# One attention and FFN block: f32 scores and their transposes replaced by two products of bf16 parts

**Profiler page.** The page is one execution under the profiler, slowest core; times in us unless marked ns, Lnnn a source line. Parts: engine busy times, 40 slices in busy tenths (PEclk is TensorE's granted clock), DMA queues, the critical chain, the costliest instruction groups (busy, mean ns, idle before and its releaser), DMA issues.

```text
span 1639.6 us, 44338 instructions
## 1 busy us (share of the span) xinstructions
PE 1537.8 (94%) x14542; PEld 1260.9 (77%) x14542; DVE 1418.8 (87%) x3098; ACT 1236.8 (75%) x3017; POOL 1160.2 (71%) x1881
## 2 busy tenths in 40 slices
PE   3599999999999999999999999999999999999985
PEld 2578888788788878878888887888888788788863
DVE  5179998989999999998999999899999989989985
ACT  2287877887787878778787877877877887787862
POOL 6567777777777777777777777777777777777732
PEclk9799999999999999999999999999999999999997
DMA  3324444443443444445344444545445443443412
GB/s 118 110 85 126 124 120 123 116 138 110 118 133 111 130 116 133 117 117 133 107 130 120 118 132 114 131 112 126 124 112 134 116 138 108 121 129 111 124 51 42
DMA packets 251762, 191.78 MB, mean 117 GB/s; under 512 B 149776, under 2 KB 202128, under 8 KB 251536
## 3 DMA queue, kind: packets, MB, share of 16 engines
q1 hardware_dynamic: 250256, 188.81, 41.7%
q10 hardware_dynamic: 1280, 0.14, 0.1%
HBM read 37.88 MB, written 16.78 MB: 33 GB/s over the span
## 4 chain that ended last, share of the span: by engine, by line
PE 74%; DVE 14%; issue 4%; POOL 1%; ACT 1%; DMA 0%; POOLq 0%; DVEq 0%; ACTq 0%
PE psum L589 11%; PE psum L617 11%; PE psum L527 10%; PE psum L537 8%; PE psum L560 5%; PE psum L517 5%; PE psum L602 5%; PE psum L544 5%; PE psum L576 4%; DVE row_max L840 4%; PE psum L510 4%; PE psum L628 3%; DVE h L868 3%; DVE gu L864 3%; DVE st L929 2%
## 5 line engine op out<-in xcount | busy, mean ns | idle before, releaser
L726 ACT ACTIVATE prob_t<-psum 128x1024 f32<-128x1024 f32 x256 | 262.3, 1025 | 96.6 <-PE psum L527 96.6
L840 DVE TENSOR_REDUCE row_max<-psum 128x8 f32<-128x1024 f32 x256 | 311.8, 1218 | 21.9 <-PE psum L517 21.1
L719 ACT ACTIVATE s_low<-psum,row_max 128x128 f32<-128x128 f32 x1024 | 279.0, 392 | 1.5 <-DVE row_max L840 1.4
L527 PE MATMUL psum<-ident,s_low 128*128 128x128 f32 x2048 | 268.0, 274 | 7.8 <-ACT s_low L719 5.5
L734 ACT ACTIVATE th<-psum,sm 128x512 f32<-128x512 f32 x256 | 176.0, 688 | 98.6 <-PE psum L617 98.6
L527 PEld LDWEIGHTS psum<-ident,s_low 128*128 128x128 f32 x2048 | 228.3, 141 | 15.3 <-ACT s_low L719 6.1
L517 PE MATMUL psum<-k_stk,q_stk 128*128 128x256 f32 x1024 | 196.8, 314 | 0.0
L868 DVE TENSOR_TENSOR h<-gu,psum 128x512 f32<-128x512 f32 x256 | 175.9, 687 | 8.8
L864 DVE SCALAR_TENSOR_TENSOR gu<-th,psum 128x512 f32<-128x512 f32 x256 | 174.8, 683 | 6.7 <-ACT th L734 6.4
L617 PE MATMUL psum<-wg_t,xq_t 128*128 128x512 f16 x512 | 154.6, 384 | 12.9 <-DVE h L868 12.1
L517 PEld LDWEIGHTS psum<-k_stk,q_stk 128*128 128x128 f32 x1024 | 151.0, 190 | 16.7 <-issue 0.2
(11 more groups left out here) (120 smaller groups left out, 3509.5 us busy)
## 6 DMA issues: line engine op xcount, KB each, us to landing
k_stk<-k_t SPq DMA_DIRECT2D x384, 128.0 KB, 2.3
q_stk<-q_t SPq DMA_DIRECT2D x192, 256.0 KB, 2.8
c_in<-in_ctx SPq DMA_DIRECT2D x64, 256.0 KB
x_in<-in_x SPq DMA_DIRECT2D x64, 256.0 KB
out<-y SPq DMA_DIRECT2D x128, 128.0 KB
h_t<-hq SPq DMA_TRANSPOSE x128, 3.2
g_nat<-in_L_ffn_w_gate SPq DMA_DIRECT2D x1, 1024.0 KB, 8.0
g_nat<-in_L_ffn_w_up SPq DMA_DIRECT2D x1, 1024.0 KB, 10.4
```

Source lines behind the costliest of these rows:

```text
L527: last = nc.tensor.transpose(S_B[half][:, n * P:(n + 1) * P], s_low[:, HPC * half + n, :], ident[:, :])
L719: last = nc.scalar.activation(s_low[:, HPC + n, :], S_B[1][:, n * P:(n + 1) * P], ACT.Identity, bias=row_max[:, HPC + n:HPC + n + 1])
L726: nc.scalar.activation(prob_t[:, HPC * half:HPC * (half + 1), :].rearrange("p h k -> p (h k)"), S_B[half], ACT.Exp).then_inc(p_ok[half], 1)
L840: nc.vector.tensor_reduce(out=row_max[:, HPC * half:HPC * (half + 1)], in_=S_B[half].rearrange("p (h k) -> p h k", k=P), axis=AX.X, op=ALU ...
```

**Old kernel.**

| what | value |
|---|---|
| time before, median of 3 runs | 1643.72 us (1641.79 to 1643.86) |
| span of the profiled execution | 1639.6 us, 44338 instructions |
| PE (TensorE matmul) busy | 1537.8 us, 94% |
| PEld (weight loads, overlap PE) busy | 1260.9 us, 77% |
| DVE (VectorE) busy | 1418.8 us, 87% |
| ACT (ScalarE) busy | 1236.8 us, 75% |
| POOL (GpSimd) busy | 1160.2 us, 71% |
| time of DMA packets, share of 16 engines | 41.7% on the main queue |
| chain of waits that ended last | PE 74%, DVE 14%, issue 4% |
| mean granted TensorE clock | 0.985 |

**Reference program.**

```python
# x, ctx: (128 sequences, 128 tokens, 256); 16 heads of 16; f32
def mha(querys, keys, values, Wq, bq, Wk, bk, Wv, bv, Wo, bo):
    q, k, v = heads(querys @ Wq.T + bq), heads(keys @ Wk.T + bk), heads(values @ Wv.T + bv)
    scores = jnp.where(causal, einsum('bhqd,bhkd->bhqk', q, k) / sqrt(16), -inf)
    attn = einsum('bhqk,bhkd->bhqd', softmax(scores, axis=-1), v)
    return merge(attn) @ Wo.T + bo
x = x + tanh(g_xattn) * mha(layernorm(x), ctx, ctx, ...)
# ffn: activations quantised to 8 bits by row maximum, ternary weights, inner size 1024
x = x + tanh(g_ffn) * bitlinear(silu(bitlinear(n, w_gate)) * bitlinear(n, w_up), w_down)   # n = layernorm(x)
```

**Patch.** q and k are split into three bf16 parts instead of two f32r parts. Of eight partition rows for each head element, two sets of stacks are made: a rough one with three products of parts, from which the row maximum is taken in natural order, and a full one with six products, in which keys are the output partitions, so that the scores come out transposed. The negated maximum, split in two bf16 parts and transposed by one small matmul, goes by DMA into two rows of the full query stack, so that the second product subtracts it. The exp reads that product. The subtraction on ScalarE and VectorE and the f32 transposes on TensorE are gone; GpSimd and ScalarE split the parts and the maximum; the mask's rows of the stacks are filled by DMAs in the setup. The lists of steps of all engines are written anew (only the head of TensorE's is shown), the gate and up products signal apart, and the pipeline is walked over 71 rounds of a pair in place of 68.

```diff
-Q_STACK, K_STACK = (HI, LO, HI), (HI, HI, LO)
+Q_STACK, K_STACK = (0, 1, 0, 1, 2, 0), (0, 0, 1, 1, 0, 2)
+ROUGH = 3
...
-    PAIR_HD = 2 * HD
-    STEP = P // PAIR_HD
-    FREE = 3
+    STEP = P // HD
+    FULL = len(Q_STACK)
     RING = 4
-    HB = HEADS // (2 * DC)
+    KEYS_IN_ROWS = (STEP - ROUGH) * HD
+    MAX_ROWS = 2
+    QUERIES_IN_ROWS = (STEP - FULL) * HD - MAX_ROWS
+    FIRST_QUERY = P - 1 - QUERIES_IN_ROWS
+    MASK_COLS = FIRST_QUERY + FIRST_QUERY % 2
...
-        q_t = sb("q_t", [P, 2, DC, 2, P], F32R)
-        k_t = sb("k_t", [P, 2, DC, 2, P], F32R)
-        q_stk = [sb(f"q_stk{n}", [P, HB, DC, 2, P], F32R) for n in range(2)]
-        k_stk = [sb(f"k_stk{n}", [P, 2, HB, DC, 2, P], F32R) for n in range(2)]
+        q_t = sb("q_t", [P, 3, DC, 2, P], BF16)
+        k_t = sb("k_t", [P, 3, DC, 2, P], BF16)
+        q_all = [sb(f"q_all{n}", [P, HPC, DC, 2, P], BF16) for n in range(2)]
+        k_all = [sb(f"k_all{n}", [P, HPC, DC, 2, P], BF16) for n in range(2)]
+        q_rough = [sb(f"q_rough{n}", [P, HPC, DC, 2, P], BF16) for n in range(2)]
+        k_rough = [sb(f"k_rough{n}", [P, HPC, DC, 2, P], BF16) for n in range(2)]
+        mx = sb("mx", [P, MAX_ROWS, HPC, DC], BF16)
+        m_rows = sb("m_rows", [MAX_ROWS * HEADS, P], BF16)
...
+                def fill(dst, src):
+                    heads = HPC * DC * 2
+                    sp.dma_start(dst.rearrange("r x c s t -> r (x c s) t"),
+                                 src.unsqueeze(1).to_broadcast((src.shape[0], heads, P))).then_inc(rows_in, 16)
+
+                sp.wait_ge(masks, 3)
+                few = QUERIES_IN_ROWS - HD
+                for n in range(2):
+                    for r in range(ROUGH, STEP):
+                        at = (r - ROUGH) * HD
+                        fill(k_rough[n][r:P:STEP], ident_b[at:at + HD, :])
+                        fill(q_rough[n][r:P:STEP], causal_t[at:at + HD, :])
+                    for dst, src in ((k_all[n], causal), (q_all[n], ident_b)):
+                        fill(dst[FULL:P:STEP], src[FIRST_QUERY:FIRST_QUERY + HD, :])
+                        fill(dst[FULL + 1:STEP * few:STEP], src[FIRST_QUERY + HD:P - 1, :])
+                    fill(k_all[n][STEP * few + FULL + 1:P:STEP], ones_b[0:MAX_ROWS, :])
+                sp.wait_ge(rows_in, 2 * (2 * (STEP - ROUGH) + 5) * 16)
...
-        S_B = [bank(0, 2), bank(2, 2)]
+        ROUGH_S, S_T = bank(0, 2), bank(2, 2)
+        MAX_T = bank(0).bitcast(BF16)[0:MAX_ROWS * HEADS, 0:P]
...
+                def stack(dst, src, part, n, done):
+                    sp.dma_start(dst[n:P:STEP].rearrange("d x c s t -> d x (c s t)"),
+                                 src[:, part].rearrange("p c s t -> p (c s t)")).then_inc(done, 16)
+
                 def spread_k(c):
                     p = c.spread
-                    sp.wait_ge(k_hi, 2 * p + 2)
-                    sp.wait_ge(k_lo, 2 * p + 2)
+                    sp.wait_ge(k_p2, 2 * p + 2)
+                    wait(sp, r_mm[1], 2 * p - 2)
+                    for n, part in enumerate(K_STACK[:ROUGH]):
+                        stack(k_rough[p % 2], k_t, part, n, k_rough_ld)
+
+                def spread_k_all(c):
+                    p = c.spread
+                    sp.wait_ge(k_p3, 2 * p + 2)
                     wait(sp, s_mm[1], 2 * p - 2)
                     for n, part in enumerate(K_STACK):
-                        for a in range(2):
-                            rows = slice(64 * a + n, 64 * a + 64, STEP)
-                            sp.dma_start(k_stk[p % 2][rows, a].rearrange("e h c s k -> e h (c s k)").bitcast(F32),
-                                         k_t[64 * a:64 * a + 64, part].rearrange("p c s k -> p (c s k)").bitcast(F32)
-                                         ).then_inc(k_ld, 16)
+                        stack(k_all[p % 2], k_t, part, n, k_all_ld)
...
+                def max_rows(c):
+                    t = c.t + 1
+                    sp.wait_ge(m_cp, t + 1)
+                    wait(sp, s_mm[1], t - 3)
+                    first = STEP * (HD - MAX_ROWS) + FULL + 1
+                    sp.dma_start(q_all[t // 2 % 2][first:P:STEP, :, :, t % 2, :].rearrange("r x c q -> r (x c) q"),
+                                 m_rows[:, :]).then_inc(m_ld, 16)
...
+                def rough(c, half):
+                    t = c.t + 1
                     p, s = t // 2, t % 2
-                    wait(pe, p_ok[half], t)
+                    if half == 0:
+                        wait(pe, m_cp, t)
+                    else:
+                        pe.wait_ge(s_max[0], t + 1)
                     for b in range(2):
-                        late = S_B[half][:, b * BANK:(b + 1) * BANK].rearrange("p (h k) -> p h k", k=P)[:, :, PAIR_HD:P]
+                        late = ROUGH_S[:, b * BANK:(b + 1) * BANK].rearrange("p (h k) -> p h k", k=P)[:, :, KEYS_IN_ROWS:P]
                         nc.tensor.matmul(late, ident_b[:, :],
-                                         causal[:, PAIR_HD:P].unsqueeze(1).to_broadcast((P, 4, P - PAIR_HD)),
+                                         causal[:, KEYS_IN_ROWS:P].unsqueeze(1).to_broadcast((P, 4, P - KEYS_IN_ROWS)),
                                          start=True, stop=False, skip_group_check=True)
-                    pe.wait_ge(k_ld, 6 * 16 * (p + 1))
-                    pe.wait_ge(q_ld, 3 * 16 * (p + 1))
-                    for g in range(4):
-                        h, c = (4 * half + g) // DC, g % DC
-                        last = nc.tensor.matmul(S_B[half][:, 2 * g * P:(2 * g + 2) * P], q_stk[p % 2][:, h, c, s, :],
-                                                k_stk[p % 2][:, :, h, c, s, :],
-                                                start=False, stop=g % 2 == 1, skip_group_check=True)
+                    pe.wait_ge(k_rough_ld, ROUGH * 16 * (p + 1))
+                    pe.wait_ge(q_rough_ld, ROUGH * 16 * (p + 1))
+                    for n in range(HPC):
+                        last = nc.tensor.matmul(ROUGH_S[:, n * P:(n + 1) * P], q_rough[p % 2][:, n, half, s, :],
+                                                k_rough[p % 2][:, n, half, s, :],
+                                                start=False, stop=n % 4 == 3, skip_group_check=True)
+                    last.then_inc(r_mm[half], 1)
+
+                def max_t(c):
+                    pe.wait_ge(mx_ok, c.t + 2)
+                    nc.tensor.transpose(MAX_T, mx[:, :, :, :].rearrange("p n x c -> p (n x c)"), ident_b[:, :]).then_inc(mx_tr, 1)
...
+                def scores(c, half):
+                    p, s = c.t // 2, c.s
+                    wait(pe, p_ok[1 - half], c.t + half)
+                    for b in range(2):
+                        early = S_T[:, b * BANK:(b + 1) * BANK].rearrange("p (h q) -> p h q", q=P)[:, :, 0:MASK_COLS]
+                        nc.tensor.matmul(early, causal[:, :],
+                                         ident_b[:, 0:MASK_COLS].unsqueeze(1).to_broadcast((P, 4, MASK_COLS)),
+                                         start=True, stop=False, skip_group_check=True)
+                    pe.wait_ge(k_all_ld, FULL * 16 * (p + 1))
+                    pe.wait_ge(q_all_ld, FULL * 16 * (p + 1))
+                    pe.wait_ge(m_ld, 16 * c.tile(0))
+                    for n in range(HPC):
+                        last = nc.tensor.matmul(S_T[:, n * P:(n + 1) * P], k_all[p % 2][:, n, half, s, :],
+                                                q_all[p % 2][:, n, half, s, :],
+                                                start=False, stop=n % 4 == 3, skip_group_check=True)
                     last.then_inc(s_mm[half], 1)
-
-                def shifted_t(c, half):
-                    pe.wait_ge(s_sub[half], c.tile(0))
-                    if half == 0:
-                        pe.wait_ge(s_sub_act, c.tile(0))
-                    for n in range(HPC):
-                        last = nc.tensor.transpose(S_B[half][:, n * P:(n + 1) * P], s_low[:, HPC * half + n, :], ident[:, :])
...
+                    if odd_before.attn:
+                        scores(odd_before, 1)
+                    if odd_before.outp:
+                        out_t(odd_before)
+                    if odd_before.ffn:
+                        gate(odd_before, 0)
+                    if even.ahead:
+                        rough(even, 0)
+                    if odd_before.ffn:
+                        up(odd_before, 0)
+                    if odd_before.outp:
+                        out_proj(odd_before)
+                    if odd_before.projects:
+                        project_qk(odd_before)
+                    if even.ahead:
+                        rough(even, 1)
+                    if even.attn:
+                        scores(even, 0)
+                    if odd_before.ffn:
+                        up(odd_before, 1)
+                        gate(odd_before, 1)
+                    if odd_before.attn:
+                        values(odd_before, 0)
+                        values(odd_before, 1)
```

(231 more changed lines are left out.)

497 lines of the change are left out of this document (203 added, 294 removed).

**Estimate beforehand.** The prediction took TensorE to bound the kernel: 1644 us less 67 for its smaller work, less 20 for shorter waits, plus 15 for setup and a longer pipeline, gives about 1572 us, with a range of 1500 to 1650.

**Outcome.** Run time went down by 5.4%.

The changed kernel takes 1554.89 us (median of 4 runs, 1551.12 to 1556.3) against 1643.7 us: the ratio is 0.9463, with an interval of 0.9449 to 0.9477, so 88.8 us or 5.4% faster. The forecast was 1572 us, in a range of 1500 to 1650.

What follows compares the result with a forecast made beforehand.

Steps and rivals of the forecast that it cites:

- TensorE bounds the kernel where the change acts: TensorE's chain through one pair is almost dense, 23.97 us; 64 pairs make 1534 us of the 1639.6 us span.
- TensorE's saving: Exchanged steps on TensorE go from 6.68 to 5.63 us per pair, 1.05 us less, or 67 us over 64 pairs.
- A product of 128 bf16 columns: Added score products on TensorE: 64 per pair at 0.055 us each, priced from two f16 transposes, 3.52 us.
- the 2.0 us that were forecast: TensorE's masks grow from 3072 to 4672 columns per pair, at 0.33 us for 768 columns: 2.0 us.
- The two small transposes: Added small transposes on TensorE, two of them, were to add 0.11 us.
- The 20 us for waits: VectorE loses a 0.686 us subtraction per tile between maximum and transposes; 20 us credited for shorter TensorE waits.
- Fill, drain and setup: DMAs filling mask rows in the setup and a longer pipeline were to lose 15 us.
- The exchange of conversions for subtractions: GpSimd gives two conversions of 0.62 us for two subtractions of 1.28 us per pair: 84 us more, staying under TensorE.
- the four small operations on the maximum: Four small operations added on GpSimd besides the exchange, given no time; GpSimd, 71% busy, was to stay under TensorE.
- The rival: Longer loop through GpSimd split and DMA holds TensorE's list 1.5 us more per pair than saved: about 1755 us; slower 0.19.

**Why the time came out near the forecast, and for another reason.**

The forecast was 1572 us and the kernel took 1554.89. It was a sum over TensorE's work: 67 us less for it, 20 us less for waits when VectorE's subtraction goes, 15 us more for setup and a longer pipeline.

**The main cause: the new lists, together with the steps that went, took a chain across the engines out of the way, and only then could TensorE's smaller work show.** In the kernel before, one pair of sequences took 24.0 us because of a chain through TensorE, VectorE and ScalarE, whatever TensorE had to do. In the trace without mask products it goes from the output projection to the residual and the second layernorm's statistics on VectorE, to ScalarE's centring and to the copy of k and the exp behind it, through the next attention steps, to the gating on VectorE and the second gate product that waits for it. Removing steps alone was not enough: with all subtractions and all f32 transposes left out, the kernel before took 1596.48 us under its old lists, 44 us less. The changed kernel has as many VectorE instructions and more busy time on TensorE (1475.0 against 1332.8 us), ScalarE and GpSimd, and is 42 us faster still, although its path to the scores is longer (rough product, maximum, split, second product). So these 42 us are due to the new lists, in which gate and up also signal apart.

**Which placement in the new lists did it is not shown.** They put the output projection and the residual ahead of the first gating; the residual starts 2.4 us behind the gate product in place of 5.6. With these two steps put late in the changed kernel, all products as changed, it took 1803.93 us, slower than the 1641 us of the kernel before. But there TensorE waits 150.8 us for the split row maximum, which stands behind the late residual on VectorE's new list. The kernel before has no such split, and its list has the row maximum ahead of the residual, so that run shows what the new lists need and not what held the old ones.

**"TensorE bounds the kernel where the change acts" is the step that failed.** It was read from a chain of waits through one pair that is almost all TensorE, 23.97 us long. With the mask products left out of the kernel before, 84 us of TensorE work by their rows and 60 us by busy time, it took 1640.26 us, 2.4 us less; TensorE merely waited instead. Its work and the chain were of nearly one length (23.5 and 24.0 us per pair), and a chain of waits shows only one of such paths. The Trainium skill says (Perfetto Trace Analysis, Identifying the Most-Contended Engine) that the busy share of matmuls is not a good measure of how close a kernel is to its roofline. No run here measures a roofline, but the busy share of 98.1% misled here too. The Trainium skill advises there to optimise the engine of the highest occupancy first, and to judge TensorE by its matmul operations and its weight loads; going by the weight loads, that would be VectorE (87%, weight loads 77%). The measurements agree only in part: left out of the kernel before, VectorE's subtraction of 0.69 us per tile gave 3 us (1639.71 us) and its smaller statistics of 0.43 us gave 29 (1611.96 us).

**The size of TensorE's saving came near, partly by luck.** Forecast were 1.05 us per pair, and its busy time fell from 23.55 to 22.52 us, 1.03 us or 66 us in all. A product of 128 bf16 columns was priced at 0.055 us and takes 0.056. The Trainium skill gives a measured gap of 56 ns for 128 columns (TensorE: Matmul & The Clock Gate, Wait — 56ns, not 53.3ns?); the trace agrees, 0.45 us for eight at a granted clock of 1.00. The masks take the 2.0 us that were forecast. The two small transposes were put at 0.055 us and take 0.16 each, so by the rows the exchanged steps save 0.78 us; where the other 0.25 us of the 1.03 come from is not shown. The saving counts only because TensorE became the limit: it is busy for 99.9% of the new period, and with some masks written twice the changed kernel took 1603.1 us, 48 us more, while TensorE's busy time rose by 51.

**The 20 us for waits had the wrong owner.** VectorE's subtraction is off the path: 3 us. TensorE's waiting did shrink by 0.43 us per pair, 27 us in all, with the new lists, so the term was near in size by luck.

**How the 88.8 us divide.** With TensorE's busy time brought near to that of before (1526.2 against 1537.8 us), the changed kernel is 40 us faster: that part is due to the new lists, to what other engines lost and, for up to 12 us, to the rest of TensorE's saving. The other 48 us are TensorE's smaller work on top of it.

**That the chain runs through the second layernorm** is shown by its smallest step: with the statistics of 0.43 us left out, the kernel before took 1611.96 us, 29 us less, and 1610.45 us with the masks left out too. Not tried is the new order alone on the old products, so how far these would get under new lists is open. An estimate from TensorE's busy time per pair, 23.55 us in the kernel before and 23.34 us in the run without the statistics, allows some 29 to 41 us.

**The rest.** Fill, drain and setup cost 6 us, not 15. GpSimd's work grew by 82 us; it is 80% busy and off the path. The exchange of conversions for subtractions was put at 84 us and is 54, the four small operations on the maximum were not priced and add 55, and its other work shrank. The rival, that the longer loop of rough product, maximum, split, transpose and DMA would hold TensorE, did not come with the lists as written: TensorE waits for the split maximum for 2.6 us in the whole run. It was close all the same: with projection and residual late, that is the wait that cost the gain.

**What to carry to other kernels.**

A TensorE that is 98% busy is not proof that it bounds: take some of its work out, where nothing depends on it, and see whether the time follows. Where engines walk fixed lists, look for the chain that goes from one tile to the next, and for the step that stands in it only because of its place in a list. When a moved step costs time, read which wait grew: here it was the row maximum behind the residual, and not the chain that the move was meant to test. When a change removes work and reorders, test both alone before either is given the credit: here the removed steps alone, with the old lists, gave 44 of 89 us.

**What the runs showed of the hardware that was not expected.**

GpSimd's subtraction of 128x512 f32 takes 1.16 us with a bf16 operand, whether it writes bf16 or f32, and 1.28 us with fp32r parts. The DMAs' share of the 16 engines rose from 0.44 to 0.66 in the steady stretch with no wait of TensorE on them there: the stacks of 128 KB land 2.4 to 3.4 us after issue; before, those of 128 KB took 2.3 and those of 256 KB 2.8.
